# Audio tower on one core: MLP and attention in one stage, projections in two fp32r passes, norm steps moved inside the tiles

## Chip, cores and metric

The kernel runs on one core of one Trainium2 chip. The metric is the device time of one launch in microseconds (us). The engines are TensorE (PE, its weight loads PEld), VectorE (DVE), ScalarE (ACT), GpSimd (POOL) and SyncE (SP). Each runs its own instruction list in order, and they meet through semaphores.

## What is computed

An input of 64 rows of 10240 samples goes through four strided convolutions with a channel norm and ReLU (128 channels, 128 positions at the end). An MLP on each position (128 to 512 to 512 to 1, exact GELU) gives an importance, from which a pooling matrix takes 128 positions to 64 tokens. Then come two residual blocks:

```python
h = tok_ref(x, ...)                                  # (64, 128, 64)
h = h + attn_ref(layernorm(h), Q, K, VO)
h = h + ffn_ref(layernorm(h), hl_w, hl_b, wq, ...)

# attn_ref, x is (b, t, 64), 8 heads of 32
q = einsum('btd,hrd->bhtr', x, Q); k = einsum('bud,hrd->bhur', x, K)
attn = softmax(einsum('bhtr,bhur->bhtu', q, k) / sqrt(d))
out = einsum('bhtd,hde->bte', einsum('bhtu,bud->bhtd', attn, x), VO)

# ffn_ref, 4 heads of 16, 4 experts each
sx = einsum('bsh,ndh->bnsd', x, hl_w) + hl_b
q = einsum('bnsd,neod->bneso', sx, wq); k, v = sx through wk, wv
att = causal softmax(q k^T); qkv = att v
mixed = softmax gate over the experts; hn = layernorm(mixed + resid) * g + b
hx = fc2(relu(fc1(hn))); hx = layernorm(hx + hn); out = hx * softmax(hx @ fgate_w)
```

## The kernel before

All is written by hand in one program: every engine's order is the order of the Python calls in its function, and no scheduler moves anything. Three phases follow each other: `conv_phase`, `mlp_phase` and `mix_phase` (which calls `attn_phase` first). `conv_phase` and `mlp_phase` each end their own block, so that all engines meet at a barrier before the next phase begins; attention and the feed-forward part (FFN below) share one block.

**MLP.** 16 groups of 4 rows. Iteration c of a loop that is written out does the first layer of group c, the second layer of group c-1, and lagging pieces of older groups, up to c-8: the logits, the pooling matrix, the pooled tokens (`products`), their channel norm (`centred`, `square`, `variance`, `scaled`, `back`, `relu`) and the token norm (`token_centred`, `token_square`, `token_variance`, `token_scaled`). After c = 15 the first layer has no more groups, and up to c = 23 only lagging pieces are left: the drain.

**Attention.** 64 tiles (one row of 128 channels by 64 tokens each), in groups of 4 (`GB`). Step j does the first scores of tile j, the second scores and exponentials of tile j-1 and the product with the values of tile j-2. Five pieces (`piece`, k = 0 to 4) project the next group: k = 0 turns its tokens (4 transposes of `xs`, which GpSimd copies), k = 1 to 4 are the q and k projections, one matmul each over 512 columns into the bank `pM`. The table `PIECES` gives each a place (r, slot), where r is the step within the group and the slot is 0 (before the second scores) or 1 (at the end of the step). The five pieces of group 0 stand in front of the loop. In the last four steps the same bank serves the first eight pieces of the FFN (`OPENING`).

**FFN.** 64 tiles again, groups of 4, 16 groups. A step has an opening (first scores), slot a, the logits product (L1909), a closing (second scores), slot b, the product with the values (L1923), slot d and the transposes of the maxima (L1929). `PIECES` now holds KX (turning), KSX (the head projection), four KQ, KK and KV; `TOKEN` places four matmul pieces X1 to X4 of the token MLP of an older group. VectorE takes the maxima `highest(0)` after the opening and `highest(1)` after the closing, and it has small norm and gate pieces, each called once in a group at a lag: `on(9, centred)` is called for the group that began 9 steps ago.

The helper `steps` writes the first `head` rounds of 8 steps out, puts the middle rounds into a hardware loop and writes the last round and the lag out; `head` is (lag + 2)/8 rounded up.

A matmul of f32 operands stands in the trace as two records, one of fp32r operands as one.

## Time and profile before

| | |
|---|---|
| Median of 3 runs | 2137.05 us (2131.13 to 2140.59) |
| The profiled execution's own time | 2142.11 us |
| Its span, first to last instruction | 2140.2 us |
| PE busy | 1945.5 us (91%) |
| VectorE busy | 1248.5 us (58%) |
| ScalarE busy | 1019.2 us (48%) |
| GpSimd busy | 816.8 us (38%) |
| TensorE clock granted, mean | 0.947 |

The busy times are sums over the whole span, in which four stages with different limits follow each other: convolutions to about 785 us, MLP to about 1132, attention to about 1548, FFN to the end. The granted clock is the share of TensorE's full 2.4 GHz; 0.5 is 1.2 GHz.

### The profile page before, as it was taken

To read this page: it belongs to the slowest core of one execution; us is meant where nothing else is said; L and a number is where in the kernel's file an instruction comes from. 1 tells how busy PE (TensorE), PEld (TensorE's weight loads), DVE (VectorE), ACT (ScalarE), POOL (GpSimd) and SP (SyncE) were. 2 spreads that over 40 slices of the span, in tenths; PEclk is the share of its full clock that TensorE was granted. 3 is DMA by queue.
4 is the path that set the end of the run, shared out by engine and by line. 5 is a ranking of instruction groups with operands and counts; after the bars stand their busy time and mean duration, and the time that the engine had idled before them with its cause. 6 is when DMAs were issued, how large, how long until landed. Compare 5 with 4: busy or idle time off the path is not lost. (4 is left out here: it accounts for less than half of the span.)

```text
span 2140.2 us, 51742 instructions
## 1 busy us (share of the span) xinstructions
PE 1945.5 (91%) x19533; PEld 1358.7 (63%) x19533; DVE 1248.5 (58%) x2198; ACT 1019.2 (48%) x2532; POOL 816.8 (38%) x1525
## 2 busy tenths in 40 slices
PE   3999999999999977999977999999999999999983
PEld 1777777777777766777753555555556666665652
DVE  4566666565666535666642444444356777776885
ACT  1565555565555543344432444444445454544541
POOL 1344343434434320444451433343302333433456
PEclk7999999999999988999975999999999999999995
DMA  2000000000000001000000000000000000000000
GB/s 82 21 11 11 11 10 10 18 12 10 10 11 0 1 1 40 1 1 1 1 1 1 2 1 0 0 0 1 2 2 3 2 5 5 7 6 6 7 5 15
DMA packets 17202, 17.74 MB, mean 8 GB/s; under 512 B 11553, under 2 KB 13633, under 8 KB 17025
## 3 DMA queue, kind: packets, MB, share of 16 engines
q1 hardware_dynamic: 17024, 15.36, 2.4%
q8 instruction: 114, 1.87, 0.4%
q14 instruction: 64, 0.52, 0.1%
HBM read 13.26 MB, written 2.10 MB: 7 GB/s over the span
## 5 line engine op out<-in xcount | busy, mean ns | idle before, releaser
L466 PE MATMUL pc<-cv_h,cv_ws 128*128 128x512 f32 x2112 | 560.5, 411 | 9.9 <-POOL cv_h L342 9.8
L466 PEld LDWEIGHTS pc<-cv_h,cv_ws 128*128 128x128 f32 x2112 | 388.7, 192 | 110.1 <-issue 9.7
L2119 DVE TENSOR_REDUCE mx_mx<-mx_pS 128x8 f32<-128x1024 f32 x128 | 156.9, 1225 | 108.3 <-PE mx_pS L1823 77.9
L325 POOL CAST cv_h<-cv_h 128x508 fp32r<-128x508 f32 x64 | 39.0, 609 | 416.7 <-DVE cv_h L643 416.7
L846 PE MATMUL ml_p<-ml_z1s,ml_w2s 128*128 128x512 f32 x768 | 190.7, 399 | 0.0
L643 DVE SCALAR_TENSOR_TENSOR cv_h<-pa,cv_h 128x512 fp32r<-128x512 f32 x256 | 164.7, 684 | 40.0 <-ACT cv_h L531 40.0
L531 ACT ACTIVATE cv_h<-pa 128x512 fp32r<-128x512 f32 x256 | 138.0, 589 | 49.5 <-PE pa L420 32.5
L846 PEld LDWEIGHTS ml_p<-ml_z1s,ml_w2s 128*128 128x128 f32 x768 | 140.1, 188 | 30.4 <-issue 2.2
L545 ACT ACTIVATE tok<-pt 128x128 f32<-128x128 f32 x448 | 118.0, 281 | 80.0 <-PE pt L432 80.0
L1823 PE MATMUL mx_pS<-mx_kT,mx_qT 32*128 32x128 f32 x2048 | 152.0, 287 | 0.0
L1832 PE MATMUL mx_pS<-mx_qA,mx_kT 32*128 32x128 f32 x2048 | 151.0, 286 | 0.0
L1823 PEld LDWEIGHTS mx_pS<-mx_kT,mx_qT 32*128 32x128 f32 x2048 | 127.3, 190 | 15.2 <-issue 12.5
L1832 PEld LDWEIGHTS mx_pS<-mx_qA,mx_kT 32*128 32x128 f32 x2048 | 126.3, 189 | 15.2 <-issue 15.2
L538 ACT ACTIVATE tok<-pc,cv_bc 128x512 f32<-128x512 f32 x112 | 77.2, 689 | 120.7 <-PE pc L466 120.7
L1297 POOL TENSOR_TENSOR at_yw<-at_yw 128x256 f32<-128x256 f32 x64 | 46.5, 727 | 221.1 <-DVE at_yw L1473 221.1
L658 DVE SCALAR_TENSOR_TENSOR tok<-tok,cv_cols,pr 128x512 f32<-128x512 f32 x112 | 83.2, 742 | 78.3 <-PE pr L441 78.3
L931 ACT ACTIVATE ml_z<-ml_p,weights 128x512 f32<-128x512 f32 x64 | 44.1, 690 | 159.4 <-PE ml_p L846 159.4
L556 ACT ACTIVATE cv_h<-tok,cv_cols 128x512 fp32r<-128x512 f32 x96 | 68.8, 717 | 82.5 <-DVE tok L658 82.5
L1460 DVE TENSOR_REDUCE at_mx<-mx_pS 128x8 f32<-128x1024 f32 x64 | 78.3, 1224 | 50.1 <-PE mx_pS L1343 50.1
L1979 ACT ACTIVATE mx_exT_last<-mx_pS 128x1024 f32<-128x1024 f32 x64 | 65.5, 1024 | 84.8 <-PE mx_pS L1832 84.8
L1994 ACT ACTIVATE mx_exT_first<-mx_pS 128x1024 f32<-128x1024 f32 x64 | 65.6, 1024 | 75.7 <-PE mx_pS L1823 74.8
L545 ACT ACTIVATION_READ_ACCUMULATOR tok<-pt 128x1 f32 x448 | 94.4, 211 | 0.0
(268 smaller groups left out, 4168.0 us busy)
## 6 DMA issues: line engine op xcount, KB each, us to landing
cv_xw<-x SPq DMA_DIRECT2D x16, 512.0 KB, 3.3
out<-tok SPq DMA_DIRECT2D x16, 128.0 KB, 2.0
weights<-mlp_w SPq DMA_DIRECT2D x1, 1024.0 KB, 7.8
feat<-w SPq DMA_DIRECT2D x1, 512.0 KB, 6.2
feat<-w SPq DMA_DIRECT2D x2, 256.0 KB, 7.2
weights<-masks SPq DMA_DIRECT2D x1, 512.0 KB, 3.4
weights<-ffq SPq DMA_DIRECT2D x1, 320.0 KB, 4.0
weights<-mlp_w SPq DMA_DIRECT2D x1, 256.0 KB, 5.3
```

The source lines that it names most:

```text
L466: m = pe.matmul(pc[:, b, :], ws[:, a, first_tap[kind] + k, :], src[k][:, c], start=(at == 0), stop=(at == total - 1))
L531: act.activation(phases0(buf, HI, q), windows0(q), ACT.Relu).then_inc(s_hi0, 1)
L538: act.activation(y[b][:, :], pc[:, b, :], ACT.Identity, bias=bc[:, BIAS[kind]:BIAS[kind] + 1]).then_inc(s_y, 1)
L545: act.activation(sq[b][:, cols], pt[:, cols], ACT.Square, accum_out=vs[b][:, x:x + 1]).then_inc(s_sq, 1)
L556: act.activation(part_of(kind, part, HI), shaped(kind, yn[b][:, :]), ACT.Relu, bias=cols[:, COL[kind][1]:COL[kind][1] + 1]).then_inc(s_rel ...
L643: dve.scalar_tensor_tensor(phases0(buf, LO, q), windows0(q), 0.0, phases0(buf, HI, q).bitcast(F32), ALU.max, ALU.subtract).then_inc(s_a0fr ...
L658: dve.scalar_tensor_tensor(yn[b][:, :], y[b][:, :], cols[:, g:g + 1], pr[:, :], ALU.mult, ALU.mult).then_inc(s_yn, 1)
L846: m2 = pe.matmul(p2[:, m, :], w2s[:, a, k, m * P:(m + 1) * P], z1s[h % 2][:, b, k, :], start=(i == 0 and k == 0), stop=(i == 2 and k == KT ...
L1460: dve.tensor_reduce(mx[:, :].rearrange("p (i c) -> p i c", c=R1)[:, :, 0:HG], pS[:, :, 0:HG * P].rearrange("p i (h u) -> p i h u", h=HG), ...
L1823: m = pe.matmul(pS[:, n, e * P:(e + 1) * P], qT[gp][rows, e, cols], kT[gp][rows, cols], start=False, stop=(e == NE - 1))
L1832: m = pe.matmul(pS[:, n, e * P:(e + 1) * P], kT[gp][rows, cols], qA[(r - lag) % 2][rows, e, :], start=False, stop=(e == NE - 1))
L2119: dve.tensor_reduce(mx[:, :, :].rearrange("p e (n c) -> p n e c", c=HP)[:, ns, :, DH], pS[:, ns, :].rearrange("p n (e t) -> p n e t", e=NE ...
```

## The change

1. The MLP no longer has a block of its own. It is built as `mlp_stage` within `mix_phase`, uses the PSUM banks of attention (`p1` is `pM` and half of `pY`, `p2` is `pS`, `pX` is `pG`) and shares memory with tensors that only later stages need. The barrier between MLP and attention goes. In its place each engine waits for `finished`, `all_banks` or `normed`.
2. The five pieces of attention's group 0 move into the MLP's drain: piece 0 into c = 18, pieces 1 to 3 into c = 19, ahead of `products`, and piece 4 into c = 20. VectorE's tables for attention go to c = 20, those for the FFN to steps 2 to 5 of attention.
3. The q and k projections become two fp32r matmuls each instead of one of f32: a high part of the weights by a tile that holds the high part of the tokens on one half of its partitions and the low part on the other, and a low part of the weights by the high part of the tokens. Attention gets its low part from VectorE (`low_parts`), the FFN its two parts from GpSimd (`parts`, two operations over 512 columns per group). This touches 4 projections in each of the 16 groups of attention and 5 in each of the FFN.
4. In the MLP, ScalarE's `square` goes behind the first GELUs and `scaled` ahead of the last second GELU; VectorE's `variance` goes behind `parts`.
5. In the FFN, VectorE's `centred`, `spread_of` and `scaled` move one step later; `centred` and `shown` now stand between the two maxima. The pieces of `PIECES` and `TOKEN` get other slots, and the lag goes from 22 to 23, which makes `head` 4 rounds instead of 3.

```diff
-        PIECES = {(0, 1): 0, (1, 0): 1, (2, 0): 2, (2, 1): 3, (3, 0): 4}
+        PIECES = {(0, 1): 0, (1, 1): 1, (2, 0): 2, (2, 1): 3, (3, 0): 4}
...
-                    m = pe.matmul(pM[:, :], wqk[:, k - 1, :], xT[:, :], start=True, stop=True)
+                pe.wait_ge(s_low, g + 1)
+                pe.matmul(pM[:, :], wh[:, k - 1, :], xB[:, :], start=True, stop=False)
+                m = pe.matmul(pM[:, :], wl[:, k - 1, :], xB[0:D, :], start=False, stop=True)
...
+        def low_parts(dve, g):
+            dve.wait_ge(s_qev, g * QP + 1)
+            dve.tensor_tensor(xB[D:P, :], pM[D:P, :], xB[D:P, :].bitcast(F32), ALU.subtract).then_inc(s_low, 1)
...
-            pool.tensor_copy(xs[:, :, :], group_of(0)).then_inc(s_xs, 1)
+            pool.tensor_copy(xs[:, :, :, :], twice(0)).then_inc(s_xs, 1)
...
+                if c == NT + 3:
+                    for k in range(1, 4):
+                        opening.piece(pe, k)
                 if group(c, 4) is not None:
                     products(c - 4)
+                if c == NT + 2:
+                    opening.piece(pe, 0)
+                if c == NT + 4:
+                    opening.piece(pe, 4)
...
-    LAG = 22
+    LAG = 23
...
-        PIECES = {(0, "a"): KX, (0, "b"): KSX, (0, "d"): KQ, (1, "a"): KQ + 1, (1, "d"): KQ + 2, (2, "a"): KQ + 3, (2, "d"): KK, (3, "d"): KV}
-        TOKEN = {(13, "b"): X1, (14, "b"): X2, (15, "a"): X3, (23, "b"): X4}
+        PIECES = {(0, "a"): KX, (0, "b"): KSX, (1, "b"): KQ, (1, "d"): KQ + 1, (2, "a"): KQ + 2, (2, "d"): KQ + 3, (3, "a"): KK, (3, "d"): KV}
+        TOKEN = {(13, "a"): X1, (14, "b"): X2, (15, "b"): X3, (24, "d"): X4}
...
-                    m = pe.matmul(pM[:, :], wqk[:, NE if k == KK else k - KQ, :], sxT[:, :], start=True, stop=True)
+                    i = NE if k == KK else k - KQ
+                    pe.wait_ge(s_sB, g + 1)
+                    pe.matmul(pM[:, :], wh[:, i, :], sB[:, :], start=True, stop=False)
+                    m = pe.matmul(pM[:, :], wl[:, i, :], sB[:, :], start=False, stop=True)
...
+        def parts(pool, g):
+            pool.wait_ge(s_qev, g * QP + KSX + 1)
+            pool.tensor_scalar(sh[:, :], sxT[:, :], low, None, ALU.mult).then_inc(s_sh, 1)
+            pool.wait_ge(s_sh, g + 1)
+            pool.tensor_tensor(sB[:, :], sh[:, :].bitcast(F32), sxT[:, :], ALU.add).then_inc(s_sB, 1)
...
+                if has(0) and r % GB == 0 and piece_at(it, r, "a") is not None:
+                    parts(pool, g + 1)
...
-                on(9, centred)
                 on(6, logits)
-                on(14, shown)
-                on(11, scaled)
                 on(19, hidden_scaled)
-                on(24, gate_logits)
+                on(25, gate_logits)
+                on(12, scaled)
```

**Order at three places.** ScalarE in an iteration of the MLP. `ml_z_1` is a second GELU (a number behind a name is that of the buffer), `ml_z` a first one, `ml_yn` is `scaled`, `ml_sq` is `square`, `ml_lsq` is `token_square`. Before:

```order
L960 ACTIVATE ml_lsq<-feat 128x256 [waits ml_lc]
L931 ACTIVATE ml_z_1<-ml_p,weights 128x512 [waits ml_m2]
L943 ACTIVATE ml_yn<-ml_cen,ml_vs 128x128 [waits ml_back,ml_std]
L943 ACTIVATE ml_yn<-ml_cen,ml_vs 128x128
L936 ACTIVATE ml_sq<-ml_cen 128x256 [waits ml_var,ml_cen]
L925 ACTIVATE ml_z<-ml_p,weights 128x512 [waits ml_zs,ml_m1] x4
L949 ACTIVATE tok<-ml_pX,weights 128x256 [waits ml_back]
```

And now:

```order
L992 ACTIVATE ml_lsq<-feat 128x256 [waits ml_lc]
L975 ACTIVATE ml_yn<-ml_cen,ml_vs 128x128 [waits ml_back,ml_std]
L975 ACTIVATE ml_yn<-ml_cen,ml_vs 128x128
L963 ACTIVATE ml_z_1<-mx_pS,weights 128x512 [waits ml_m2]
L957 ACTIVATE ml_z<-mx_pM,weights 128x512 [waits ml_zs,ml_m1]
...
L957 ACTIVATE ml_z<-mx_pY,weights 128x512 [waits ml_zs,ml_m1]
L968 ACTIVATE ml_sq<-ml_cen 128x256 [waits ml_var,ml_cen]
```

The three operations that stood between the last second GELU and the first of the first GELUs have left that place.

PE at attention's step 61, slot 1, where the FFN's first KQ stands. L1399 (L1510 now) is the step's last product, which VectorE's `yw` reads, and L1343 (L1454 now) are the scores of step 62. Before:

```order
L1388 MATMUL mx_pG<-weights,at_sT 128x128 [waits at_sev]
L1391 MATMUL mx_pG<-weights,at_mx 128x128 [waits at_max]
L1399 MATMUL mx_pY<-weights,at_cT 128x64 [waits at_cev]
L1399 MATMUL mx_pY<-weights,at_cT 128x64 x7
L1629 MATMUL mx_pM<-mx_sxT,weights 128x512 [waits mx_qev]
L1343 MATMUL mx_pS<-at_kT,at_qT 128x128 [waits at_exp]
```

And now, the same place on PE:

```order
L1499 MATMUL mx_pG<-weights,at_sT 128x128 [waits at_sev]
L1502 MATMUL mx_pG<-weights,at_mx 128x128 [waits at_max]
L1510 MATMUL mx_pY<-weights,at_cT 128x64 [waits at_cev]
L1510 MATMUL mx_pY<-weights,at_cT 128x64 x7
L1740 MATMUL mx_pM<-mx_sB,mx_wh 128x512 [waits mx_qev,mx_sB]
L1741 MATMUL mx_pM<-mx_sB,mx_wl 128x512
L1454 MATMUL mx_pS<-at_kT,at_qT 128x128 [waits at_exp]
```

On GpSimd, the last additions ahead of `parts` now are those of the same step 61; L1420 waits for VectorE's `yw` (`at_w`), whose buffer is called `mx_prod` here:

```order
L1420 TENSOR_TENSOR mx_prod<-mx_prod 128x256 [waits at_w]
L1423 TENSOR_TENSOR mx_prod<-mx_prod 128x128 [waits at_half]
L1426 TENSOR_TENSOR mx_prod<-mx_prod 128x64 [waits at_half]
L1429 TENSOR_TENSOR tok<-tok,mx_prod 128x64 [waits at_half]
L1765 TENSOR_SCALAR mx_sh<-mx_sxT,weights 128x512 [waits mx_qev]
L1768 TENSOR_TENSOR mx_sB<-mx_sh,mx_sxT 128x512 [waits mx_sh]
```

What was a wait for ScalarE alone has become one for a tile that GpSimd makes behind the additions of the same step.

VectorE in the FFN's loop, from the second maximum of the group's first step (r = 0) to the first maximum of the next. `mx_om` is the masked product with the values, `mx_qA` the input of the next second scores. Before:

```order
L2119 TENSOR_REDUCE mx_mx<-mx_pS 128x2x4 [waits mx_s,mx_tx]
L2141 TENSOR_TENSOR mx_om<-mx_pY,mx_mskT 128x512 [waits mx_gl,mx_pv]
L2098 TENSOR_REDUCE mx_gtop<-mx_gr 128x4 [waits mx_gr]
L2100 TENSOR_TENSOR mx_gt<-mx_gr,mx_gtop 128x16 [waits mx_gm,mx_tz]
L2125 TENSOR_TENSOR mx_qA<-mx_qT,mx_pY 128x512 [waits mx_t,mx_tz]
```

And now:

```order
L2272 TENSOR_REDUCE mx_mx<-mx_pS 128x2x4 [waits mx_s]
...
L2296 TENSOR_TENSOR mx_om<-mx_pY,mx_mskT 128x512 [waits mx_gl]
L2215 TENSOR_TENSOR mx_fg<-mx_fg,mx_istd 128x256 [waits mx_std]
...
L2216 TENSOR_TENSOR mx_fg<-mx_fg,weights 128x256 [waits mx_f]
...
L2217 TENSOR_TENSOR mx_f<-mx_fg,weights 128x256 [waits mx_f]
...
L2278 TENSOR_TENSOR mx_qA<-mx_qT,mx_pY 128x512 [waits mx_t]
```

The three products of `scaled` have come from the end of the fourth step, r = 3, to the end of r = 0.

## Rows read from the trace of the kernel before

**Rows 1.** Busy time by stage: start:end, length, busy (count) per engine, clock, DMA share, GB/s.

```profile
850.00:1100.00 250.00, 237.96 (x1221) 190.07 (x1220) 153.57 (x365) 99.22 (x183) 115.28 (x154) 1.00 0.00 1
1100.00:1146.00 46.00, 21.11 (x76) 11.02 (x79) 17.60 (x53) 12.86 (x29) 24.58 (x42) 0.51 0.00 0
...
1200.00:1500.00 300.00, 284.81 (x4071) 171.41 (x4068) 123.50 (x200) 144.62 (x276) 119.49 (x254) 1.00 0.00 0
...
1610.00:1790.00 180.00, 177.22 (x2807) 113.74 (x2807) 134.19 (x221) 92.80 (x150) 65.16 (x58) 1.00 0.02 4
```

**Rows 2.** Groups by line, PE matmuls: form, count, busy us, mean ns, idle before.

```profile
L846 PE MATMUL ml_p<-ml_z1s,ml_w2s 128*128 128x512 f32 x768 | 190.7, 399 | 0.0
...
L1629 PE MATMUL mx_pM<-mx_sxT,weights 128*128 128x512 f32 x160 | 90.3, 646 | 2.6 <-ACT mx_sxT L1638 0.9
...
L1332 PE MATMUL mx_pM<-at_xT,weights 64*128 64x512 f32 x128 | 78.0, 692 | 2.7 <-ACT at_qT L1412 1.4 <-ACT at_kT L1412 0.7 <-ACT at_xT L1412 0.7
```

**Rows 3.** Waits of PE in the MLP, 850 to 1100: us in total, times, longest.

```profile
PE ml_p L837 <- ACT ml_z L925: 9.1, 11, 0.9
PE ml_pX L863 <- ACT ml_yn L943: 2.7, 2, 1.4
```

**Rows 4.** Timeline in an MLP iteration: start, length, instruction, idle before.

```profile
992.81 0.69 ACT L943 ACTIVATE ml_yn<-ml_cen,ml_vs 128x128 f32<-128x128 f32 x2
...
994.42 1.66 PE L837 MATMUL ml_p<-ml_fs,ml_w1s 128*128 128x512 f32 x6 [0.88 <-ACT ml_z L925]
```

**Rows 5.** Timeline from the MLP's drain to attention's first maximum.

```profile
1119.05 1.12 PE L893 MATMUL ml_pX<-ml_fT,ml_wm 128*64 128x128 f32 x8 [1.10 <-POOL ml_wm L1009]
...
1127.31 0.56 ACT L949 ACTIVATE tok<-ml_pX,weights 128x256 f32<-128x256 f32 x1 [0.78 <-PE ml_pX L863]
...
1131.33 0.42 DVE L1125 TENSOR_TENSOR feat<-feat,ml_lvar 128x256 f32<-128x256 f32 x1 [1.41 <-POOL ml_lvar L992]
...
1147.15 1.23 DVE L1460 TENSOR_REDUCE at_mx<-mx_pS 128x8 f32<-128x1024 f32 x1 [11.10 <-PE mx_pS L1343]
```

**Rows 6.** Waits in attention, 1170 to 1545: us in total, times, longest.

```profile
DVE at_rs L1468 <- PE mx_pG L1391: 106.1, 61, 4.2
...
PE mx_pY L1360 <- DVE at_yw L1473: 8.3, 29, 0.4
PE mx_pM L1329 <- POOL at_xs L1287: 7.9, 13, 0.7
```

**Rows 7.** Timeline of an attention step near its end (last product, then GpSimd's last addition).

```profile
1532.83 1.11 PE L1399 MATMUL mx_pY<-weights,at_cT 64*128 64x64 f32 x16
...
1536.96 0.32 POOL L1306 TENSOR_TENSOR tok<-tok,at_yw 128x64 f32<-128x64 f32 x1 [0.18 <-POOL at_yw L1303]
```

**Rows 8.** GpSimd groups by line: 512 columns, two inputs; 256 and 508 columns, one input.

```profile
L325 POOL CAST cv_h<-cv_h 128x508 fp32r<-128x508 f32 x64 | 39.0, 609 | 416.7 <-DVE cv_h L643 416.7
...
L1710 POOL TENSOR_TENSOR mx_half<-mx_prod 128x512 f32<-128x512 f32 x16 | 20.3, 1268 | 2.9 <-POOL mx_prod L1705 2.9
```

**Rows 9.** GpSimd's copy of the tokens (durations min, median, max in ns).

```profile
L1287 POOL COPY at_xs<-feat x15: 397/398/1402, 1134.2 to 1490.5; 128x256 f32 x12, 128x256 f32<-128x256 f32 x3
```

**Rows 10.** Timeline of PE in an FFN step r = 0: slot a, then the closing's masks.

```profile
1703.23 0.44 PE L1617 MATMUL mx_pM<-weights,mx_xs 128*128 128x128 f32 x2
...
1704.98 0.41 PE L1781 MATMUL mx_pS<-mx_causalT,mx_eye 32*32 32x512 bf16 x8 [0.46 <-DVE mx_mx L2119]
```

**Rows 11.** One line of VectorE, `hid + f` of `second`: durations min, median, max in ns.

```profile
L2081 DVE TENSOR_TENSOR mx_hid<-mx_hid,mx_f x16: 757/2039/2041, 1674.3 to 2121.9; 128x256 f32<-128x256 f32 x16
```

**Rows 12.** The chain that ended last, 1739 to 1811: KSX of successive groups, and issue.

```profile
1739.09 1.06 PE mx_pM L1623 x4
...
1771.67 1.06 PE mx_pM L1623 x4
...
1799.58 2.62 issue
...
1809.30 1.86 PE mx_pM L1623 x4
```

More of the change, by code:

```diff
@@ L744, with mlp_stage @@
 D = TN
-def mlp_phase(nc, sem, d, wts, feat, tok):
+Opening = namedtuple("Opening", "weights copies low tables piece take")
+MlpStage = namedtuple("MlpStage", "program finished first_banks all_banks normed")
+def mlp_stage(nc, sem, d, wts, feat, tok, block, banks, kept, passing):
     HI, LO = 0, 1
@@ L1461, in body @@
                                       pS[:, :, 0:HG * P].rearrange("p i (h u) -> p i h u", h=HG), AX.X, ALU.max).then_inc(s_max, 1)
+                if has(0) and r % GB == 1 and piece_at(it, r, 1) is not None:
+                    low_parts(dve, it * 2 + r // GB + 1)
+                for part in range(4):
+                    if is_step(it, r, 2 + part):
+                        first.constants(dve, part)
                 for lag, work in ((9, scaled), (7, squared), (6, summed)):
```

404 lines of the change are left out of this document (250 added, 154 removed).

## The prediction

> **What bounds the kernel now.** I read the busy time by stage first. In the MLP TensorE is busy 238 of 250 us, in attention 284.8 of 300 and in the FFN 177.2 of 180, at the full clock, while no other engine is over 75% in any of them (VectorE in the FFN, 134.2 of 180) [rows 1]. So three stages are bound by TensorE's own work, and what shortens that work there shortens the kernel, until another engine's result comes too late. The exception is the stretch from 1100 to 1146 us, the MLP's drain and attention's start: 21.1 us of matmuls in 46, at half clock [rows 1]. That stretch is a chain of waits. Next I read the groups by line for the price of a projection [rows 2], then the waits of TensorE for what is left over in each stage [rows 3, 6, 10], and last the timeline where things move [rows 4, 5, 7].
>
> **The price of a projection.** A line of f32 matmuls has two records for each matmul. The FFN's 80 projections are busy 90.3 us, 1.13 us each; attention's 64 take 78.0 us, 1.22 each, some of them at half clock [rows 2]. These times include a tail that the next matmul overlaps; in the chain a pair in place takes 1.05 to 1.06 us, as KSX does for its columns [rows 12]. An fp32r matmul of 512 columns costs 190.7/768 = 0.248 us in a row of them [rows 2]. Two make 0.50. A projection is thus 0.56 us shorter on TensorE, wherever TensorE is the limit.
>
> **The change part by part**, against the profiled execution's own 2142.11 us, which lies 5 us (0.24%) above the median.
>
> *A, order in the MLP.* TensorE waits 9.1 us in 11 places for the first GELU and 2.7 us in 2 places for `scaled` [rows 3]. The timeline shows why: ScalarE does `scaled` (0.69) and `square` between the last second GELU and the first one, and TensorE stands 0.88 us before its third block of the first layer [rows 4]. Both now stand elsewhere. `variance` comes later on VectorE, so that GpSimd makes its inverse ahead of the importance's power and VectorE waits there; the engine has 96 us free in 250 [rows 1], and the results are wanted an iteration later, so I book that at nothing (if the cover were gone, at up to 1 us per iteration, 11 in all). The second GELU itself still stands ahead, so I leave 0.15 us per iteration: 11.8 - 1.7 = **-10** (-6 to -12).
>
> *B, from MLP to attention.* The last `relu` of the MLP ends at 1127.31 + 0.56 = 1127.87, VectorE's last token scaling at 1131.33 + 0.42 = 1131.75, and attention's first maximum starts at 1147.15 [rows 5]. In between lie the barrier, the turning and four cold projections. After the change the projections are done by then, so the first maximum starts right behind the token scaling: 1147.15 - 1131.75 = 15.4 us less. But pieces 1 to 3 stand ahead of `products` in c = 19, and `low_parts` ahead of `centred`. The last `products` began at 1119.05 after a wait for GpSimd [rows 5]; three pieces at half clock, each two matmuls of about 0.5 us (0.248 us doubled) and an eviction, for which I take the 0.56 of `relu` and a hop, are by this estimate some 1.75 us each. I put the delay of the drain at 5.4 us, between 1.5 (if they fill the gap) and 9. Sum **-10** (-6 to -14).
>
> *C, attention.* 60 projections are left in the loop: -33.6. A step that ends without a piece lets TensorE wait 0.29 us (8.3 in 29) for VectorE's `yw` [rows 6]; three steps in four now end with a piece instead of two, -0.3 per group, -4. GpSimd's copy of `xs` is now 512 columns, 0.61 by the conversion of 508, against 0.40 [rows 8, 9], and TensorE already waits for it, 7.9 us in 13 places [rows 6]: +0.2 per group, +3. `low_parts` (estimated at 0.7 to 0.84, since 256 columns take 0.42 [rows 5]) and VectorE's tables (an estimate of up to 1.5 us in each of four steps) lie in the time in which VectorE waits for the transposed sums, 106.1 us in 61 steps, 1.7 each [rows 6]; nothing. If that cover were gone, the four steps would cost 5 us. Sum **-35** (-24 to -40).
>
> *D, the FFN's group 0 inside attention.* Five projections, -2.8. But KQ at step 61 waits for `parts`, and `parts` stand on GpSimd behind the additions that can only begin after `yw` of this same step. From the end of L1399 (1532.83 + 1.11) to the end of the additions (1536.96 + 0.32) are 3.3 us [rows 7]; `parts` add 0.6 and 1.27 [rows 8] and three hops of 0.2 [rows 7]. TensorE has nothing else to do: 5.8 us. Behind TensorE's wait stand the scores of step 62. I add 2 us for work at half clock after it. Sum **+5** (+1 to +8, the low end if the waits of later steps shrink in turn).
>
> *E, the FFN's other 15 groups.* 2.8 us less work each. But the short slots uncover VectorE. With only KX in slot a (0.44 us in its record, of which I count 0.27 and take the rest for its tail), TensorE waits 0.46 us for the first maximum [rows 10]; so a slot of 0.73 us covers it. X1 with the gate product about does; KQ+2 and KK at 0.50 leave 0.23 each, where 1.05 us or more stood before. The move of `scaled` (three times 0.42 us, by the token scaling of the same size [rows 5]) ahead of the next step's maximum leaves some 0.3 more. I book 0.8 back, between 0 and 1.8: 15 x 2.0 = **-30** (-15 to -42).
>
> *F, the loop.* KSX of one group and the next are 32.6 us apart inside an iteration of the hardware loop (1739.09 to 1771.67), and 37.6 across its end, with 2.62 us of issue [rows 12]. With four rounds written out in front the loop has three iterations instead of four, one end less: **-6** (0 to -8, since this is one end of several).
>
> *G, the rest.* The end of the FFN has the same serial operations; the added lag step holds no tile, and its work is hidden behind the older group's inverses. Nothing; at most +3.
>
> Sum: -10 - 10 - 35 + 5 - 30 - 6 = -86. 2142 - 86 = 2056 for an execution like the profiled one, and against the median 2137 - 86 = **2051**.
>
> **A rule against it.** VectorE's `hid + f` over 256 columns takes 2.04 us in the median and 0.76 at least [rows 11]: where it is slow, GpSimd's `mixture` runs at that moment, so a collision costs 1.28 us. `parts` bring 2 GpSimd operations per group. They also push `mixture` back, so that this collision falls away and another one, with `scaled` right behind, may take its place; the sum above counts neither. The Trainium skill (GPSIMD Engine Reference, the table of the engine's facts) says that GpSimd shares its SBUF interfaces with VectorE and contends with VectorE instructions that read two SBUF inputs. The trace agrees, with 2.04 against 0.76.
>
> **The rivals.**
>
> *Collisions and short slots eat more.* One collision per group on the path, 15 x 1.28 = 19 us: 2070. If in addition the FFN gives back the full 1.8 us per group (15 x 1.0) and attention comes out at -24, 2070 + 15 + 11 = 2096. For it: VectorE is the second engine in the FFN, with 134 of 180 us. Against it: slots that hold a projection today have 1.05 us, and 0.73 is enough.
>
> *The order gains more.* If the removed collision of `hid + f` frees the first step and nothing replaces it, E reaches -42, and C -38: 2037.
>
> *The MLP's drain gets nothing.* If the pieces wait on each other behind `low_parts` as they did behind the barrier, B is 0: 2061. This alone is inside the forecast's spread.
>
> *Slower: the clock.* In the drain and at attention's start, where TensorE is busy less than half the time, the granted clock is 0.51, the lower level of 1.2 GHz [rows 1]. Attention now has less TensorE work in each tile, and at step 61 a stop of 6 us. An attention step takes 375/61 = 6.1 us [rows 6], of which TensorE works 95% [rows 1]; at half clock that is at most 5.8 us more, and I take 5.5. So 16 of the 128 tiles cancel the gain, and 24 make 2137 - 86 + 132 = 2183. For it: that 0.51. Against it: attention keeps TensorE 95% busy at full clock, and the work left in a step is still five sixths of it. [...]
>
> **How the numbers follow.** Forecast (2051, within 14 us) 0.55; collisions and short slots (2065 to 2096) 0.22; more gain (below 2037) 0.15; the saved work turns nearly all into waits, within 0.5% of before, 0.04; clock, slower, 0.04. The range 2022 to 2090 leaves out a part of the second case and both last ones. A measurement of this kernel can tell 0.5% (10.7 us). Faster by more: 0.92, same 0.04, slower 0.04.
>
> **What would show it.** A: no wait of TensorE for the first GELU above 0.3 us. B: first attention maximum some 4 us behind the last token scaling, `products` of the last group delayed by 3 to 6 us. C: projections 0.25 us a matmul, tiles of 5.4 us instead of 6.0. D: one wait of TensorE near 6 us for `sB`, by far the longest of attention. E: groups of 30 to 31 us instead of 32.5, new waits for the first maximum at r = 1 to 3. F: two loop ends. I would be wrong if fp32r matmuls next to f32 ones cost more than 0.25 us, if the pieces wait for `low_parts` or `sB` in every group, or if the clock is below 0.95 in attention.

## The result and the profile after the change

The changed kernel takes 2107.09 us (median of 4 runs, 2106.19 to 2107.53), the kernel before 2136.28 (4 runs). The ratio is 0.9867, with a 95% interval of 0.9846 to 0.9887: 29 us less, where the prediction had 86 and a range from 2022 to 2090. It was right in direction and wrong in size; the range did not hold the time, and the time lies between the prediction's second case (2065 to 2096) and its "within 0.5% of before", in neither. The profiled execution has a span of 2105.3 us against 2140.2, a difference of 34.9.

Two pages can be compared by marks that both have. I use the first and last matmul of the MLP's first layer, attention's first scores, and the head projection KSX of a group. The answers for these lines, before and then after, with first and last start:

```profile
L837 PE MATMUL ml_p<-ml_fs,ml_w1s x192: 388/392/797, 815.9 to 1067.6; 128*128 128x512 f32 x192
L1343 PE MATMUL mx_pS<-at_kT,at_qT x1024: 270/270/578, 1145.8 to 1528.8; 32*128 32x128 f32 x171
L1623 PE MATMUL mx_pM<-mx_xT,weights x64: 379/379/795, 1517.4 to 2018.9; 128*128 128x256 f32 x64
```

```profile
L862 PE MATMUL mx_pM<-ml_fs,ml_w1s x96: 389/392/796, 815.3 to 1057.7; 128*128 128x512 f32 x96
L1454 PE MATMUL mx_pS<-at_kT,at_qT x1024: 270/270/578, 1127.6 to 1507.2; 32*128 32x128 f32 x171
L1732 PE MATMUL mx_pM<-mx_xT,weights x64: 379/379/795, 1488.3 to 1979.5; 128*128 128x256 f32 x64
```

The last first-layer matmul after the change is that of the other bank, at 1058.4. Group 1 of the FFN has its KSX at 1551.59 before and 1529.30 after, group 15 at 2018.1 and 1978.7. So the span divides as follows (us):

| Stretch | Before | After | Difference | Forecast |
|---|---|---|---|---|
| MLP, first to last first-layer matmul (A) | 251.7 | 243.1 | -8.6 | -10 |
| to attention's first scores (B) | 78.2 | 69.2 | -9.0 | -10 |
| to the first KSX (C) | 371.6 | 360.7 | -10.9 | -35 |
| FFN, KSX of group 0 to group 1 (D) | 34.2 | 41.0 | +6.8 | +5 |
| group 1 to group 15 (E and F) | 466.5 | 449.4 | -17.1 | -36 |
| last KSX to the end (G) | 122.1 | 126.6 | +4.5 | 0 |

With 0.6 us ahead of the MLP these make the 34.9. The miss stands in C and E, and a smaller part in G.

**By stage.** The windows of [rows 1] in the changed kernel, same columns:

```profile
850.00:1100.00 250.00, 241.89 (x1238) 192.81 (x1236) 157.80 (x378) 103.27 (x186) 116.54 (x164) 0.98 0.00 1
...
1200.00:1500.00 300.00, 280.14 (x4116) 179.50 (x4112) 134.11 (x214) 146.58 (x280) 123.03 (x258) 0.99 0.00 0
1610.00:1790.00 180.00, 175.07 (x2926) 120.93 (x2926) 139.57 (x241) 92.08 (x160) 89.92 (x77) 1.00 0.02 5
```

TensorE still sets the pace in three stages and more work fits into each window. In attention its idle part grew from 15 to 20 us, in the FFN from 2.8 to 4.9.

**MLP (A).** The waits of TensorE between 850 and 1100, where [rows 3] had 9.1 us for the first GELU and 2.7 for `scaled`, no longer name either; the longest left is this:

```profile
PE mx_pY L908 <- DVE ml_neg L1112: 2.5, 1, 2.5
```

It belongs to the drain, which now begins inside the window.

**From MLP to attention (B).** The timeline that answers to [rows 5], last `products`, first scores, last token scaling, first maximum:

```profile
1119.17 1.12 PE L918 MATMUL mx_pG<-ml_fT,ml_wm 128*64 128x128 f32 x8
...
1127.57 1.24 PE L1454 MATMUL mx_pS<-at_kT,at_qT 32*128 32x128 f32 x16 [0.85 <-ACT tok L981]
...
1130.54 0.42 DVE L1166 TENSOR_TENSOR feat<-feat,ml_lvar 128x256 f32<-128x256 f32 x1 [1.40 <-POOL ml_lvar L1031]
1130.88 1.22 DVE L1557 TENSOR_REDUCE at_mx<-mx_pS 128x8 f32<-128x1024 f32 x1
```

The maximum starts right behind the token scaling. From `products` to the maximum it is 11.7 us instead of 28.1, 16.4 less (15.4 forecast). But `products` comes 60.8 us behind the last first-layer matmul instead of 51.5: the drain is 9.3 longer up to there, the upper bound of that term, and not 5.4. By the prediction's own mark, the first maximum, B is thus -7.1; by the first scores, the mark of the table, it is -9.0.

**A projection in attention (C).** Matmuls (PE) first, then the weight loads (PEld) of the same stretch; the time in place is from one start to the next:

```profile
1329.34 0.49 PE L1343 MATMUL mx_pM<-at_xB,mx_awh 128*128 128x512 f32 x1
1329.76 0.50 PE L1344 MATMUL mx_pM<-at_xB,mx_awl 64*128 64x512 f32 x1
1330.19 0.73 PE L1454 MATMUL mx_pS<-at_kT,at_qT 32*128 32x128 f32 x16
...
1329.33 0.19 PEld L1343 LDWEIGHTS mx_pM<-at_xB,mx_awh 128*128 128x128 f32 x1
1329.76 0.18 PEld L1344 LDWEIGHTS mx_pM<-at_xB,mx_awl 64*128 64x128 f32 x1 [0.24 <-issue]
```

The pair stands for 0.85 us, not 0.50: each pass takes 0.43. Over the 53 pairs from 1162 to 1470 it is 0.859 each, where 51 f32 projections took 1.061 before. The second column of the loads shows why: the load for the second pass (64 rows, `64*128`) begins at 1329.76, when the first pass (128 rows) is through.

**The wait for `sB` (D).** GpSimd's `parts` and the FFN's first KQ in attention's step 61:

```profile
1494.95 1.57 POOL L1765 TENSOR_SCALAR mx_sh<-mx_sxT,weights 128x512 fp32r<-128x512 f32 x1
1496.70 1.26 POOL L1768 TENSOR_TENSOR mx_sB<-mx_sh,mx_sxT 128x512 fp32r<-128x512 f32 x1 [0.18 <-POOL mx_sh L1765]
1498.01 0.79 PE L1740 MATMUL mx_pM<-mx_sB,mx_wh 128*128 128x512 f32 x1 [6.38 <-POOL mx_sB L1768]
...
1499.16 1.24 PE L1454 MATMUL mx_pS<-at_kT,at_qT 32*128 32x128 f32 x16
```

TensorE stands 6.38 us (5.8 forecast), and the records behind it are at half clock (1.24 us instead of 0.73). The sum behind the 5.8 was not right in its terms: `parts` take 3.0 us, since their first operation takes 1.57 where 0.6 was forecast (1.56 to 1.57 in all 16 groups), and it starts right behind the additions, where a hop of 0.2 had been added.

**A projection in the FFN (E).** Here both passes have 128 rows:

```profile
1749.23 0.47 PE L1740 MATMUL mx_pM<-mx_sB,mx_wh 128*128 128x512 f32 x1
1749.54 0.40 PE L1741 MATMUL mx_pM<-mx_sB,mx_wl 128*128 128x512 f32 x1
1749.77 0.60 PE L2077 MATMUL mx_pY<-weights,mx_mx 128*128 128x128 f32 x4
```

The pair takes 0.54 us here; over the five pairs of the group from 1739.80 to 1770.75 it is 0.57 in the median and 0.58 in the mean. An f32 projection took 0.98 in the mean of the group from 1739.05 of the kernel before. So 0.41 is saved, not 0.56. The groups are 28.9 us long instead of 29.9 as long as no token pieces run, and 30.9 instead of 32.5 with them. What is given back stands mostly in TensorE's waits for VectorE's maxima, here between 1530 and 1970:

```profile
PE mx_pS L1929 <- DVE mx_mx L2272: 12.0, 34, 1.4
```

### The profile page after: what moved, and what is told of

The parts are those of the page before. It is cut to its first block, busy times and chain, and to the rows that moved or that the text cites. A ratio compares the mean times of both kernels' runs of the same rounds, so it can differ in the third digit from the quotient of the medians.

```text
span 2105.3 us, 51706 instructions
## 1 busy us (share of the span) xinstructions
PE 1907.9 (91%) x19533; PEld 1373.0 (65%) x19533; DVE 1256.9 (60%) x2221; ACT 1012.7 (48%) x2532; POOL 865.2 (41%) x1559
## 4 chain that ended last, share of the span: by engine, by line
PE 44%; DVE 8%; issue 4%; POOL 4%; ACT 1%; POOLq 0%; DVEq 0%; ACTq 0%
PE mx_pS L871 9%; PE mx_pS L1980 3%; PE mx_pY L2071 3%; DVE mx_mx L2272 3%; PE mx_pY L1471 2%; PE mx_pY L1510 2%; PE mx_pS L1929 2%; PE mx_pS L1971 2%; PE mx_pS L1454 2%; PE mx_pS L1491 2%; PE mx_pM L1344 1%; PE mx_pG L1477 1%; PE mx_pM L1343 1%; PE mx_pM L862 1%; PE mx_pM L1732 1%
## 5 line engine op out<-in xcount | busy, mean ns | idle before, releaser
L871 PE MATMUL mx_pS<-ml_z1s,ml_w2s 128*128 128x512 f32 x768 | 191.8, 400 | 0.0
L531 ACT ACTIVATE cv_h<-pa 128x512 fp32r<-128x512 f32 x256 | 137.8, 588 | 49.3 <-PE pa L420 32.5
L871 PEld LDWEIGHTS mx_pS<-ml_z1s,ml_w2s 128*128 128x128 f32 x768 | 141.1, 189 | 30.2 <-issue 2.2
L1980 PEld LDWEIGHTS mx_pS<-mx_qA,mx_kT 32*128 32x128 f32 x2048 | 127.4, 190 | 15.4 <-issue 15.4
L1420 POOL TENSOR_TENSOR mx_prod<-mx_prod 128x256 f32<-128x256 f32 x64 | 46.5, 726 | 194.9 <-DVE mx_prod L1575 194.9
L963 ACT ACTIVATE ml_z<-mx_pS,weights 128x512 f32<-128x512 f32 x64 | 44.1, 688 | 141.8 <-PE mx_pS L871 141.8
```

Source lines behind the costliest of these rows:

```text
L531: act.activation(phases0(buf, HI, q), windows0(q), ACT.Relu).then_inc(s_hi0, 1)
L871: m2 = pe.matmul(p2[:, m, :], w2s[:, a, k, m * P:(m + 1) * P], z1s[h % 2][:, b, k, :], start=(i == 0 and k == 0), stop=(i == 2 and k == KT ...
L1980: m = pe.matmul(pS[:, n, e * P:(e + 1) * P], kT[gp][rows, cols], qA[(r - lag) % 2][rows, e, :], start=False, stop=(e == NE - 1))
```

## The experiments

Each kernel was compared with the kernel before on its own chip. I give its ratio and, in us, its distance to the changed kernel, (ratio - 0.9867) x 2136. The half-width of an interval is 0.1 to 0.3%, and the changed kernel's own is 0.2%, so a distance is good to some 5 to 8 us; where less matters, the traces decide. Lines left out of a diff are marked `...`.

**1. Full rows in attention's second pass.**

```diff
-                m = pe.matmul(pM[:, :], wl[:, k - 1, :], xB[0:D, :], start=False, stop=True)
+                m = pe.matmul(pM[:, :], wl[:, k - 1, :], xB[:, :], start=False, stop=True)
...
-            dve.tensor_tensor(wl[:, :, :], wqk[0:D, :, :], wh[0:D, :, :].bitcast(F32), ALU.subtract).then_inc(s_wl, 1)
+            dve.tensor_tensor(wl[:, :, :], wqk[:, :, :], wh[:, :, :].bitcast(F32), ALU.subtract).then_inc(s_wl, 1)
```

The tile `awl` grows from D to P rows with it.

> Edit: the second pass of attention's projections reads a low weight part of 128 rows (the lower 64 rows hold the same low part again) and all 128 rows of the token tile, instead of 64 rows of both. Same number of matmuls, same columns; the product gains the term low by low. Theory 1 (the weight load of a pass whose rows differ from those of the pass before is not hidden: 0.43 us in place instead of the 0.33 and 0.25 of the FFN, where both passes have 128 rows): the first pass falls from 0.43 to about 0.33 us, the pair from 0.86 to about 0.75, so 64 x 0.11 = 7 us less, 2100 us. Rival (an fp32r matmul alone in its place costs 0.43 whatever its rows): the pair stays at 0.86 and the time at 2107.

Ratio 0.9783 (0.9751 to 0.9815): 18 us less than the changed kernel. Its timeline, matmuls and then loads:

```profile
1317.01 0.50 PE L1343 MATMUL mx_pM<-at_xB,mx_awh 128*128 128x512 f32 x1
1317.35 0.40 PE L1344 MATMUL mx_pM<-at_xB,mx_awl 128*128 128x512 f32 x1
1317.68 0.73 PE L1454 MATMUL mx_pS<-at_kT,at_qT 32*128 32x128 f32 x16
...
1317.01 0.19 PEld L1343 LDWEIGHTS mx_pM<-at_xB,mx_awh 128*128 128x128 f32 x1
1317.12 0.19 PEld L1344 LDWEIGHTS mx_pM<-at_xB,mx_awl 128*128 128x128 f32 x1
```

The second load now runs under the first pass. The pair takes 0.67 us here and 0.661 as a mean of 55, 0.198 less; 64 of them are 12.7 us. I had expected 7, since I took only the first pass to shrink; the second does too, 0.43 to 0.33. Theory 1 stands, the rival falls. Most of the other 5 us are the clock's: between 1140 and 1160 it is granted at 0.63 in the profile of the changed kernel and at 0.96 in this one. The profiles below give this a price. Experiments 6, 7, 10 and 11 leave the code from attention's first scores up to its last steps as it is, have the clock at 0.92 to 0.99 there and take 356.1 to 356.2 us from the first scores to the first KSX; the changed kernel and experiments 5, 9 and 13 have it at 0.50 to 0.68 and take 360.7. That is 4.6 us with no edit in the stretch. This experiment's 343.3 us are 12.8 less than 356.1, so I count only 12.7 for the edit.

**2. The reverse in the FFN: half the rows in the second pass.**

```diff
-                    m = pe.matmul(pM[:, :], wl[:, i, :], sB[:, :], start=False, stop=True)
+                    m = pe.matmul(pM[:, :], wl[0:D, i, :], sB[0:D, :], start=False, stop=True)
```

> Edit: in the FFN the second pass of each of the 80 projections reads 64 rows of the low weights and of the token tile instead of 128; the other half of the low part's product is left out. Same number of matmuls and columns. Theory 1 (a change of rows between two matmuls exposes the weight load, 0.19 us, and the wait for the first to drain): the pair goes from 0.57 us in place to about 0.86, as in attention: 80 x 0.29 = 23 us more, of which some is hidden in waits for VectorE that the changed kernel has: 2120 to 2130. Rival (the FFN's pair is short for another reason, its place or its neighbours): 2107.

Ratio 0.9963 (0.9951 to 0.9975): 21 us more, for less arithmetic. The pairs of a group take 0.85 us each:

```profile
1730.85 0.50 PE L1740 MATMUL mx_pM<-mx_sB,mx_wh 128*128 128x512 f32 x1
1731.28 0.50 PE L1741 MATMUL mx_pM<-mx_sB,mx_wl 64*128 64x512 f32 x1
1731.71 0.66 PE L2077 MATMUL mx_pY<-weights,mx_mx 128*128 128x128 f32 x4
```

With experiment 1 this shows the cause from both sides: two matmuls with different rows cost 0.10 us more each in attention than two of the same rows, and 0.14 in the FFN. The Trainium skill (TensorEngine Tiling (Array Packing), Key Properties) says that changing the tiling mode, and not just the tile, drains TensorE. The traces agree, with 0.85 us against 0.57 in the FFN and 0.86 against 0.66 in attention.

**3. One f32 matmul again, in attention.**

```diff
-                pe.matmul(pM[:, :], wh[:, k - 1, :], xB[:, :], start=True, stop=False)
-                m = pe.matmul(pM[:, :], wl[:, k - 1, :], xB[0:D, :], start=False, stop=True)
+                m = pe.matmul(pM[:, :], wqk[0:D, k - 1, :], xB[0:D, :].bitcast(F32), start=True, stop=True)
```

> Edit: attention's 64 projections as one f32 matmul each again (64 rows of the token tile, of which only the high part is used, so the low part's term is left out); pieces, places and low_parts as in the changed kernel. By the traces of both kernels the pair of passes takes 0.86 us in place and the f32 projection 1.06: 64 x 0.20 = 13 us more, 2120. By the prediction's price (0.56 saved each) it would be 36 us more, 2143.

Ratio 0.9919 (0.989 to 0.9948): 11 us more, near the 13 of the traces and far from the 36 of the prediction's price.

**4. One f32 matmul again, in the FFN.**

```diff
-                    pe.wait_ge(s_sB, g + 1)
-                    pe.matmul(pM[:, :], wh[:, i, :], sB[:, :], start=True, stop=False)
-                    m = pe.matmul(pM[:, :], wl[:, i, :], sB[:, :], start=False, stop=True)
+                    m = pe.matmul(pM[:, :], wqk[:, i, :], sxT[:, :], start=True, stop=True)
...
-            parts(pool, 0)
+            pass
...
-                if has(0) and r % GB == 0 and piece_at(it, r, "a") is not None:
-                    parts(pool, g + 1)
```

> Edit: the FFN's 80 projections as one f32 matmul each again, without parts and without the wait for sB; places, norm order and lag as in the changed kernel. By the traces a pair takes 0.57 us in place and an f32 projection 0.98: 80 x 0.41 = 33 us more, of which up to 0.8 us a group (12) come back because the slots cover VectorE's maxima again, and 6.8 because the wait at attention's step 61 is gone: 2107 + 33 - 12 - 7 = 2121, between 2121 and 2133. By the prediction's price (0.56 each) 45 us more before the same two: 2133 to 2145. If GpSimd's parts cost the FFN time by collisions, the result is lower, below 2118.

Ratio 0.9952 (0.9932 to 0.9973): 18 us more, inside the first case. This kernel has the new order of the FFN without its two passes. From its first KSX (1488.6) to its end (2127.5) it takes 638.9 us, where the kernel before takes 622.8 and the changed one 617.0. So for projections of full length the new order and slots are 16 us worse than the old, 10.6 of it behind the last KSX.

**5. The old order under the two passes.** `centred` back to lag 9 and `shown` to lag 14, both behind the second maximum, `spread_of` to 10, `scaled` to 11, and the slots as near to the old ones as `parts` let them be.

```diff
-        PIECES = {(0, "a"): KX, (0, "b"): KSX, (1, "b"): KQ, (1, "d"): KQ + 1, (2, "a"): KQ + 2, (2, "d"): KQ + 3, (3, "a"): KK, (3, "d"): KV}
-        TOKEN = {(13, "a"): X1, (14, "b"): X2, (15, "b"): X3, (24, "d"): X4}
+        PIECES = {(0, "a"): KX, (0, "b"): KSX, (1, "a"): KQ, (1, "d"): KQ + 1, (2, "a"): KQ + 2, (2, "d"): KQ + 3, (3, "b"): KK, (3, "d"): KV}
+        TOKEN = {(13, "b"): X1, (14, "b"): X2, (15, "a"): X3, (24, "d"): X4}
```

> Edit: two passes as changed, but the FFN's norm pieces at their old lags and places (centred at 9 and shown at 14 behind the second maximum, spread_of at 10, scaled at 11) and the slots as near to the old ones as the wait for parts allows (KQ at the start of r = 1, KK in slot b of r = 3; X1, X2, X3 as before, X4 in slot d). Theory from the f32 run: from its first KSX to the end the FFN of that run took 638.9 us against 622.8 of the kernel before, with a loop end fewer, so the new order costs some 16 to 23 us; then this run gains 10 to 20: 2092. Rival from the run with centred behind the second maximum (12 us slower): the new order is what makes short slots bearable, and the old one loses with them: 2115 to 2125.

Ratio 0.9992 (0.9979 to 1.0005): 27 us more, which leaves nothing of the whole change. My theory fell. The rival had the direction, and the time of some 2134 is still 9 us beyond its 2125. TensorE's longest waits between 1530 and 1970 in this run:

```profile
PE mx_pS L1929 <- DVE mx_mx L2272: 18.6, 24, 1.8
PE mx_pM L1740 <- POOL mx_sB L1768: 11.0, 13, 1.1
...
PE mx_pM L1946 <- DVE mx_hT L2229: 4.5, 10, 0.6
```

In the changed kernel the first is 12.0 us in 34 places and the other two are not there. So the order and the slots of the change belong to the two passes: with them they are worth 27 us, and with f32 projections they cost 16. Which share is the order's and which the slots', no run separates. The 11.0 us for `sB` come with the slot, since KQ stands half a step earlier here and `parts` take 3.0 us behind KSX's eviction.

**6. `centred` alone behind the second maximum.** `on(10, centred)` from ahead of `spread_of` to ahead of `logits`.

> Edit: VectorE's centred in the FFN stands behind the second maximum again, in the same step; all else as changed. Theory: centred between the two maxima makes the second maximum late by 0.7 us once per group and TensorE's new waits (12.0 us in 34 between 1530 and 1970) are part of that; behind the second maximum it makes the next qA and first maximum late instead: 0 to 6 us less, 2104. Rival: the place is as good as the other, the wait moves to the first maximum: 2107.

Ratio 0.9927 (0.9911 to 0.9942): 13 us more instead of 0 to 6 less. The waits for the maxima grow to 19.9 us in 32 places. What is late there is the next step's first maximum: at the end of a step `centred` stands ahead of `logits`, `hidden_scaled` and `gate_logits` in a row that only the next maximum closes, while between the maxima VectorE now waits instead (0.8 us more a group).

**7. `parts` ahead of the additions of step 61.**

```diff
+                if opening_at(j, 0) == 1:
+                    first.parts(pool)
                 if has(2):
                     h, b = yw[r % 2], j - 2
...
-                if opening_at(j, 0) == 1:
-                    first.parts(pool)
```

> Edit: on GpSimd the two operations of parts for the FFN's group 0 stand ahead of the additions of attention's step 61 instead of behind them. Theory: TensorE's 6.4 us wait for sB at step 61 was the queue of GpSimd (the additions wait for yw of the same step); ahead of them parts starts when ScalarE has evicted KSX, and the wait falls under 1 us. The additions come up to 1.9 us later, which nobody waits for. Gain 5.5 to 6.5 us plus up to 1 us of half clock: 2101. Rival: the time is only moved, the step's y and the additions end later and KQ's evictions or the next steps wait in turn: within 2 us of 2107.

Ratio 0.9841 (0.9809 to 0.9873): 6 us less, with an interval that overlaps that of the changed kernel, so the trace decides:

```profile
PE mx_pM L1740 <- POOL mx_sB L1768: 1.8, 1, 1.8
```

It is the wait between 1470 and 1520 that was 6.4. From the first KSX to the second it is 36.0 us instead of 41.0. The wait is not under 1, since `parts` take 3.0 us behind KSX's eviction and TensorE has other work for only a part of it. GpSimd's queue was the cause of the other 4.6.

**8. The copy of the tokens a step earlier.**

```diff
+            pool.wait_ge(s_q, 1)
+            pool.tensor_copy(xs[:, :, :, :], twice(1)).then_inc(s_xs, 1)
...
-                if has(0) and r % GB == 0 and piece_at(it, r, 1) is not None:
-                    pool.wait_ge(s_q, g * QP + 1)
+                if has(0) and r % GB == GB - 1 and (not isinstance(g, int) or g < NG - 2):
+                    pool.wait_ge(s_q, g * QP + QP + 1)
                     mark(pool, s_poolmark)
-                    pool.tensor_copy(xs[:, :, :, :], twice(g + 1)).then_inc(s_xs, 1)
+                    pool.tensor_copy(xs[:, :, :, :], twice(g + 2)).then_inc(s_xs, 1)
```

> Edit: GpSimd's copy of the tokens for the next group stands at r = 3 of the group before, ahead of that step's additions, instead of at r = 0 behind the power of the token norm. Theory: TensorE's 10.8 us in 14 waits for that copy in attention fall to nothing: 9 to 11 us less, 2097. Rival: the wait is only exchanged for one for VectorE's yw (0.28 us each) or for the maximum: at least 4 us of it come back, 2101.

Ratio 0.9808 (0.979 to 0.9826): 13 us less. TensorE's waits in attention, 1150 to 1470, changed kernel and then this one:

```profile
PE mx_pM L1339 <- POOL mx_axs L1410: 10.8, 14, 0.9
PE mx_pY L1471 <- DVE mx_prod L1575: 3.5, 14, 0.3
```

```profile
PE mx_pY L1473 <- DVE mx_prod L1577: 3.7, 15, 0.3
```

The 10.8 us are gone and nothing took their place. The first scores to the first KSX are 344.7 us, 11.4 less than the 356.1 of the kernels with the same early clock.

**9. ScalarE's order in the MLP undone.** The expectation names VectorE's `variance` too; the kernel that ran leaves it behind `parts`, where the change had put it.

```diff
             for c in range(NT + LAG):
+                if group(c, 5) is not None:
+                    square(c - 5)
                 if group(c, 0) is not None:
                     for m in range(KT):
                         first_gelu(c, m)
-                if group(c, 5) is not None:
-                    square(c - 5)
...
-                if group(c, 5) is not None:
-                    scaled(c - 5)
                 if group(c, 1) is not None:
                     second_gelu(c - 1, 3)
+                if group(c, 5) is not None:
+                    scaled(c - 5)
```

> Edit: the order in the MLP as before the change (ScalarE's square ahead of the first GELUs and scaled behind the last second GELU, VectorE's variance ahead of parts); all else as changed. Theory (part A of the prediction): TensorE waits 0.9 us for the first GELU again in 10 or 11 iterations, 10 us more, 2117. Rival: the MLP's 10 us came from the shared stage and its banks and not from the order, then the time stays within 3 us of 2107 and no such waits appear.

Ratio 0.988 (0.9864 to 0.9897): 3 us more, where 10 were expected; the interval holds 6. The waits are back to the tenth:

```profile
PE mx_pM L862 <- ACT ml_z L957: 9.1, 11, 0.9
PE mx_pG L888 <- ACT ml_yn L975: 2.7, 2, 1.4
```

From the first to the last first-layer matmul it is 251.4 us against 243.1, so ScalarE's order is the cause of A. But the drain is 67.6 us long instead of 69.2 and gives 1.6 back, which leaves 6.7.

**10, 11, 12. The FFN's hardware loop.** `steps` with `head=3` and with `head=7` (no loop) in the changed kernel, and with `head=4` in the kernel before.

> Edit: the FFN's head is 3 rounds again, so its hardware loop has four iterations instead of three. Part F of the prediction: one loop end more, 5 to 8 us in the traces (gaps between KSX of successive groups of 39 to 40 us at a loop end against 32): 2107 + 6 = 2113. Rival: a round written out for the first time costs the engines their instruction fetch as a loop end does, then within 2 us of 2107.

> Edit: the FFN has no hardware loop any more, all rounds are written out (head 7). If a loop end costs 5 to 8 us by itself, the two or three ends left give 12 to 18 us: 2092. Rival, as for the kernel with three rounds: written-out code has to be fetched too and the gaps move or stay, 2107.

> Edit: the kernel before the change with four rounds of the FFN written out ahead of its loop instead of three; nothing else. Part F of the prediction by itself: one loop end fewer, 5 to 8 us: 0.3% less than before. The traces show an iteration of the loop 5.5 to 7.7 us longer than two groups outside it in the kernel before, and 9.9 in the changed one, whose loop then costs as much with three iterations as the old one with four. Rival: in this kernel the ends are hidden, within 0.1% of before.

Three rounds: 0.9899 (0.9884 to 0.9915), 7 us more. No loop: 0.9766 (0.9751 to 0.978), 22 us less. Both have the early clock of experiment 1 in their profiles, so up to 4.6 us of each distance can be the clock's: the end of a loop may cost more than the 7, and the loop as a whole less than the 22. The kernel before with four rounds: 1.0009 (1.0 to 1.0019), no gain. In the chain of the changed kernel and then of the one without a loop, KSX of successive groups and, in the first, the two long stretches of issue:

```profile
1770.78 1.06 PE mx_pM L1732 x4
...
1802.43 1.06 PE mx_pM L1732 x4
...
1829.77 2.44 issue
1833.07 2.40 issue
1842.41 2.00 PE mx_pM L1732 x4
```

```profile
1769.93 1.06 PE mx_pM L1732 x4
...
1800.80 1.06 PE mx_pM L1732 x4
...
1831.67 1.06 PE mx_pM L1732 x4
```

Without a loop every group takes 30.9 us, and the written-out code has no gaps of its own. From group 1 to group 15 that kernel takes 430.7 us instead of 449.4, and its end is 5.9 longer, with 10.2 us at half clock that the changed kernel's end does not have. With the loop, two groups take 71.6 us (1770.78 to 1842.41) instead of 61.7, so an iteration costs 9.9; KSX at 2.00 us instead of 1.06 shows that half clock follows the stop. In the kernel before, two groups without a loop end between them take 65.0 and an iteration 70.6 to 72.7, 5.6 to 7.7 more. In that kernel with four rounds it is 73.6:

```profile
1828.68 1.13 PE L1623 MATMUL mx_pM<-mx_xT,weights 128*128 128x256 f32 x4
...
1902.26 0.92 PE L1623 MATMUL mx_pM<-mx_xT,weights 128*128 128x256 f32 x3
```

Its next iteration takes 72.7. The two long ones cost 16.3 us more than plain groups, the three of the kernel before 19.0, so most of the saving was paid again. The clock shows where most of it went. In the 20 us around each loop end (from 1800, 1870 and 1940 us) it is granted at 0.91, 0.83 and 0.91 in the kernel before, with four rounds at 0.74 both times (from 1855 and 1925). Estimated from these rows, as the missing share of 20 us, the half clock costs 2 to 3 us at an end of the kernel before and 5 at one of the kernel with four rounds. In the changed kernel it is 0.74 at both ends (from 1830 and 1900) and at all three with `head=3`; by the same estimate that is 5 of an iteration's 9.9 us. Why the half clock lasts longer in some kernels stays open.

**13. Older pieces first, for the end.** In VectorE's step `hidden_spread` and `gate_share` ahead of `centred` and `spread_of`.

> Edit: on VectorE in the FFN, hidden_spread and gate_share stand ahead of centred and spread_of in a step, instead of behind them. Theory for the end (63.7 us from the last second scores to the end, 58.0 before the change): centred waits for GpSimd's mixture of the youngest group, and the older groups' pieces queue behind it, so that GpSimd's mixture and its powers no longer overlap anything; with the older pieces first, 1 to 4 us come back at the end and nothing changes in the loop: 2104. Rival: the end is bound by GpSimd's own work in series whatever VectorE's order, 2107.

Ratio 0.9849 (0.9836 to 0.9863), 4 us less, and its interval overlaps that of the changed kernel. From the last second scores to the end it is still 63.4 us (63.7 in the changed kernel, 58.0 before). The theory fell. GpSimd's powers in the kernel before, whose last scores stand at 2082.2, and in the changed one, at 2041.6:

```profile
2092.22 2.90 POOL L1700 TENSOR_TENSOR mx_hstd<-mx_hstd,mx_mhalf 128x16 f32<-128x16 f32 x1 [0.18 <-POOL mx_hstd L1697]
...
2105.30 3.09 POOL L1700 TENSOR_TENSOR mx_istd<-mx_istd,mx_mhalf 128x16 f32<-128x16 f32 x1 [0.18 <-DVE mx_hstd L2089]
```

```profile
2068.62 2.91 POOL L1844 TENSOR_TENSOR mx_hstd<-mx_hstd,mx_mhalf 128x16 f32<-128x16 f32 x1 [0.18 <-POOL mx_hstd L1841]
2071.99 2.90 POOL L1844 TENSOR_TENSOR mx_istd<-mx_istd,mx_mhalf 128x16 f32<-128x16 f32 x1 [0.18 <-POOL mx_istd L1841]
```

The last group's `istd` ends 26.2 us behind the last scores before and 33.3 after. With `spread_of` a step later, it now stands behind an older group's `hstd` in GpSimd's queue, and the last group's X1 to X4 wait for it. This is read from the rows and was not tried.

**14. The gains together.** Full rows, `parts` ahead, the early copy, and both stages written out without a loop.

> Edit: the changed kernel with the four gains together: full rows in attention's second pass, parts ahead of the additions at step 61, the copy of the tokens a step earlier, and both stages written out without a hardware loop. If they add up: 17 + 4 + 10 + 20 = 51 us less than 2107, 2056; attention's own loop ends may give up to 5 more. If the shorter steps of attention uncover VectorE (its yw and maxima), the first three together give 20 instead of 31: 2067.

2053.13 us (2050.88 to 2055.39), ratio 0.9636 (0.9619 to 0.9652): 49 us less than the changed kernel and 78 less than the kernel before. Expected were 51 less. Attention's stretch, first scores to first KSX, is 332.8 us instead of 360.7: 27.9 less, where full rows (12.7), the copy (10.8) and the early clock (4.6) make 28.1. So these add up, and writing out attention's own loop, which only this kernel does, added nothing that can be seen. From group 1 to group 15 it is 20.8 less. TensorE in attention is at 98.7% of the window:

```profile
1200.00:1440.00 240.00, 236.86 (x3608) 153.45 (x3610) 120.03 (x190) 128.50 (x246) 105.54 (x225) 1.00 0.01 2
```

## Why the prediction was wrong

**The step that failed first is the price.** "Two make 0.50. A projection is thus 0.56 us shorter on TensorE": the 0.248 us came from 768 matmuls in a row [rows 2], all of 128 rows, each with its weight load hidden under the one ahead. In attention the pair has two kinds of rows and the scores around it a third, so neither load of the pair is hidden: 0.86 us, 0.20 saved. In the FFN it is 0.57, and the f32 projection that it replaces had been 0.98 in place there and not 1.06: 0.41 saved. For 60 projections in attention that is 12.1 us instead of 33.6, for 15 groups in the FFN 30.6 instead of 42. Experiments 1 to 4 show it. The miss of this term is 21.5 + 11.4 = 33 us of the 51 between the forecast sum and the trace (86 - 35). The prediction named the case at its end ("fp32r matmuls next to f32 ones cost more than 0.25 us") and gave it neither a price nor a chance. The weight loads' own records could have given a bound: 0.19 us each, 0.248 + 0.19 = 0.44 if exposed.

- **A** was right in mechanism and size: -8.6 in the MLP. What was missing is the drain, which gives back 1.6 (experiment 9).
- **B** was right in the gain, 16.4 against 15.4. The delay of the drain was 9.3, its upper bound, and not 5.4; 1.6 of it belongs to the new order of A and 7.7 to the rest, the moved pieces among it. Had the mark been the maximum, B would be -7.1.
- **C**, the small terms held: the waits for `yw` fell from 7.2 us in 25 places to 3.5 in 14 between 1150 and 1470 (-4 forecast), those for the copy rose from 7.4 in 12 to 10.8 in 14 (+3 forecast), and `low_parts` stayed hidden. Only the price of the projections was wrong.
- **D** had the wait, its cause and the half clock behind it. That 5.8 came near 6.38 is in part luck: `parts` were priced 1.0 us too short, and a hop that was counted is not there.
- **E**: apart from the price, "I book 0.8 back" per group was near. With 2.04 us less work a group is 1.0 to 1.7 shorter, so 0.4 to 1.0 come back, as waits for the maxima (12.0 us in 34 places) and at loop ends. The collision of `hid + f` fell away as forecast (median 2.04 to 0.425 us), and nothing large took its place. Its price had been read too low: the two executions at 0.76 us run beside another GpSimd operation, so against 0.425 a collision costs 1.6 us and not 1.28.
- **F** had the number of loop ends right and not their price. A loop end fewer is worth 7 us or more in the changed kernel and nothing in the kernel before (experiments 10 and 12). But the two long iterations left cost 9.9 and 10.3 us more than plain groups, the three of the kernel before 5.6 to 7.7 each: 20 us against 19, so that the loop as a whole gave nothing. The clock at the ends, 0.74 now and 0.83 to 0.91 before, is most of the difference; the prediction had read the 37.6 of rows 12 as a fixed price.
- **G** was wrong: the end is 4.5 us longer. The serial operations are the same; their order on GpSimd is not, which is the likely cause by the rows of experiment 13 and was not tested.
- **The rivals**: "collisions and short slots" reached to 2096 and had the right place for E's part, not the right cause. "The order gains more" adds up to 2036 and not 2037; it did not come. The slow clock in many tiles did not come either: 0.99 in attention.

## What to carry to other kernels

A matmul's price from a long row of equal ones holds only between neighbours with the same rows of the array; where the rows change, add the weight load. It can pay to compute more: 64 more rows in a pass made it shorter. And when work between two waits is halved, ask first what had been hidden behind it: here the same two passes gained or lost 27 us with the order and the slots of the small pieces around them.

## What the runs showed of the hardware

- A weight load of 128 rows began 0.11 us after the start of a matmul of 128 rows and ran under it (1317.12, experiment 1); one of 64 rows began 0.42 us after such a matmul, when its columns were through (1329.76, changed kernel). The Trainium skill (TensorE: Matmul & The Clock Gate, "What overlaps and what doesn't") says that a load overlaps matmuls in flight only when the row group differs. Here the load with the same rows overlapped, and the measurement decides.
- An end of the FFN's hardware loop, with four engines in it, costs some 6 to 10 us a turn: 2 to 5 us of issue on TensorE and then a stretch at half clock (granted 0.74 to 0.91 over 20 us). Written out, the same rounds ran without a gap. It is not so for every loop: attention's, of the same four engines and with turns of 46.2 us, shows no issue on TensorE between 1128 and 1490, and with full rows a step takes 5.14 or 5.80 us both in the loop (experiment 1) and written out (experiment 14). What makes the difference was not tested.
- The return of the full clock at attention's start lay at different times in profiles of kernels that do the same work there: at 1154.8 us in the changed kernel and at 1143.3 in the one without the FFN's loop. The stretch from the first scores to the first KSX is 360.7 us with the late return and 356.1 with the early one.
